# Direct parts of an interaction network: summed over d once a tile, or added up over a block and summed once

## What was changed

Layers 0 and 1: tile 0 of a block is not summed; at tile 1 VectorE adds the two buffers into `block_sum_10`, and at tiles 2 and 3 adds one more. Layer 2: ScalarE writes tile 0's part straight into `block_sum_2`, and VectorE adds the other three. `logits` sums the two totals over d. The counts of the semaphores follow, and ScalarE's write of tile 0 waits for the totals of the block before to be summed.

```diff
--- before.py
+++ after.py
@@ -62,6 +62,7 @@
 HID1, HID2 = 512, 256
 GATHERS = (AHEAD, TURNED_FIRST - AHEAD, FIELDS - TURNED_FIRST)
 STORES = 16 * 3
+SUMS_2 = TILES - 1
 
 
 def first_field(k):
@@ -259,8 +260,8 @@
 
         direct_10 = sb("direct_10", [P, 2, COLS])
         direct_2 = sb("direct_2", [P, COLS])
-        tile_sums_10 = sb("tile_sums_10", [P, TILES, P])
-        tile_sums_2 = sb("tile_sums_2", [P, TILES, P])
+        block_sum_10 = sb("block_sum_10", [P, COLS])
+        block_sum_2 = sb("block_sum_2", [P, COLS])
         logit_10 = sb("logit_10", [P, P])
         logit_2 = sb("logit_2", [P, P])
         wt1_10 = sb("wt1_10", [P, HID1])
@@ -593,11 +594,15 @@
                 nc.scalar.activation(direct_10[0:HALF, q % 2, :], z_of(q)[HALF:P, :], ACT.Relu,
                                      bias=bias[1][HALF:P, :]).then_inc(z_evac[1], 1)
 
-            def direct_all(tile, q, contracted):
+            def direct_all(i, q, contracted):
                 act.wait_ge(product_used, contracted)
-                if not (isinstance(tile, int) and tile == 0):
-                    act.wait_ge(summed_2, tile)
-                nc.scalar.activation(direct_2[:, :], z_of(q)[:, :], ACT.Relu, bias=bias[2][:])\
+                if q == 0:
+                    if not is_first(i):
+                        act.wait_ge(logits_ready, i)
+                elif not (is_first(i) and q == 1):
+                    act.wait_ge(summed_2, SUMS_2 * i + (q - 1))
+                to = block_sum_2 if q == 0 else direct_2
+                nc.scalar.activation(to[:, :], z_of(q)[:, :], ACT.Relu, bias=bias[2][:])\
                     .then_inc(z_evac[2], 1)
 
             def evac_h1(i, stored):
@@ -645,7 +650,7 @@
                         if next_zeroth:
                             stack(tile + 1)
                         if not (first and q == 0):
-                            direct_all(tile - 1, q - 1, number(i, first_layer[0]))
+                            direct_all(i if q > 0 else i - 1, (q - 1) % TILES, number(i, first_layer[0]))
                         if q == 1 and not first:
                             evac_h2(i - 1)
 
@@ -681,7 +686,7 @@
             with act.Fori(1, BLOCKS - 1) as i:
                 work(i)
             work(BLOCKS - 1, last=True)
-            direct_all(TILES * BLOCKS - 1, TILES - 1, number(BLOCKS - 1, LAST[-1][-1]) + 1)
+            direct_all(BLOCKS - 1, TILES - 1, number(BLOCKS - 1, LAST[-1][-1]) + 1)
             evac_h1(BLOCKS - 1, BLOCKS)
             evac_h2(BLOCKS - 1)
             evac_y(BLOCKS - 1)
@@ -757,23 +762,22 @@
 
                 dve.wait_ge(z_evac[0], TILES * i + q + 1)
                 dve.wait_ge(z_evac[1], TILES * i + q + 1)
-                nc.vector.tensor_reduce(tile_sums_10[:, q, :],
-                                        direct_10[:, q % 2, :].rearrange("p (d b) -> p b d", b=P),
-                                        AX.X, ALU.add).then_inc(summed_10, 1)
+                before = direct_10[:, 0, :] if q == 1 else block_sum_10[:, :]
+                nc.vector.tensor_add(block_sum_10[:, :], before, direct_10[:, q % 2, :])\
+                    .then_inc(summed_10, 2 if q == 1 else 1)
 
             def sum_2(i, q):
                 dve.wait_ge(z_evac[2], TILES * i + q + 1)
-                nc.vector.tensor_reduce(tile_sums_2[:, q, :], direct_2[:, :].rearrange("p (d b) -> p b d", b=P),
-                                        AX.X, ALU.add).then_inc(summed_2, 1)
+                nc.vector.tensor_add(block_sum_2[:, :], block_sum_2[:, :], direct_2[:, :]).then_inc(summed_2, 1)
 
             def logits(i):
 
                 dve.wait_ge(summed_10, TILES * (i + 1))
-                dve.wait_ge(summed_2, TILES * (i + 1))
+                dve.wait_ge(summed_2, SUMS_2 * (i + 1))
                 if not is_first(i):
                     dve.wait_ge(h1_ready, i)
-                for out, sums in ((logit_10, tile_sums_10), (logit_2, tile_sums_2)):
-                    last = nc.vector.tensor_reduce(out[:], sums[:, :, :].rearrange("p q b -> p b q"), AX.X, ALU.add)
+                for out, sums in ((logit_10, block_sum_10), (logit_2, block_sum_2)):
+                    last = nc.vector.tensor_reduce(out[:], sums[:, :].rearrange("p (d b) -> p b d", b=P), AX.X, ALU.add)
                 last.then_inc(logits_ready, 1)
 
             dve.wait_ge(pair_loaded, 16 * 2 * BANDS)
@@ -790,13 +794,15 @@
                         dve.wait_ge(pair_loaded, 16 * 2 * BANDS * (tile + 2))
                         dve.wait_ge(stack_ready, tile + 2)
                         make(i, next_zeroth)
-                    if q > 0:
+                    if q > 1:
                         sum_2(i, q - 1)
-                    elif not first:
+                    elif q == 0 and not first:
                         sum_2(i - 1, TILES - 1)
                         logits(i - 1)
+                    if q == 1 and not first:
                         dve.wait_ge(logits_ready, i)
-                    sum_10(i, q)
+                    if q > 0:
+                        sum_10(i, q)
                     dve.wait_ge(xk_ready[2], tile + 1)
                     make(i, second_layer)
 
```

## The program it belongs to

```python
for idx, (W, b) in enumerate(params):
    z = jnp.einsum('bhd,bkd,hks->bsd', x0, xk, W) + b[None, :, None]
    z = jax.nn.relu(z)
    if idx != n_layers - 1:
        half = z.shape[1] // 2
        xk = z[:, :half, :]
        direct.append(z[:, half:, :])
    else:
        direct.append(z)
logit = jnp.sum(jnp.concatenate(direct, axis=1), axis=-1)
...
h = jnp.concatenate([z, dense_ctx], axis=1)
h = jnp.maximum(h @ W_top1 + b_top1, 0.0)
h = jnp.maximum(h @ W_top2 + b_top2, 0.0)
y = h @ W_top3
```

## The kernel as it stood

| | |
|---|---|
| time, median of three runs | 2587.69 us (2586.69 to 2588.95) |
| profiled execution: its time, its span | 2588.73 us, 2586.9 us |
| granted TensorE clock, mean | 0.997 of full speed |
| TensorE matmul busy | 2476.9 us (96%) |
| VectorE busy | 2244.9 us (87%), 2042 instructions |
| GpSimd busy | 2130.7 us (82%) |
| ScalarE busy | 1293.9 us (50%) |
| chain that ended last | PE 81%, DMA 10%, DVE 2%, POOL 2%, issue 2%, SPq 2%, ACT 1% |

### One profiled run, no edit

How to read it: one execution, slowest core, us unless ns; L and a number is a source line. 1 busy time by engine, 2 the same in 40 slices (tenths; PEclk the granted TensorE clock), 3 DMA queues, 4 the chain that set the end, 5 groups by cost and what they waited for, 6 DMA issues and landing times.

```text
span 2586.9 us, 32534 instructions
## 1 busy us (share of the span) xinstructions
PE 2476.9 (96%) x8896; PEld 1597.8 (62%) x8896; DVE 2244.9 (87%) x2042; ACT 1293.9 (50%) x1504; POOL 2130.7 (82%) x1303
## 2 busy tenths in 40 slices
PE   0599999999999999999999999999999999999998
PEld 0366666666666666666666666666666666666665
DVE  1599989899888989989899888989989899888986
ACT  1255545445455555545545455545545545455543
POOL 6698888888887888889888888988889888886654
PEclk9999999999999999999999999999999999999999
DMA  4757657566666647657566666647656666666631
GB/s 90 174 197 223 185 161 218 150 203 212 160 194 206 187 157 221 191 156 214 153 205 207 171 188 205 197 144 220 202 150 209 164 201 200 186 179 199 213 126 72
DMA packets 122575, 471.44 MB, mean 182 GB/s; under 512 B 26091, under 2 KB 58030, under 8 KB 82291
## 3 DMA queue, kind: packets, MB, share of 16 engines
q1 hardware_dynamic: 93520, 461.35, 58.6%
q0 software_dynamic: 19968, 5.15, 2.3%
q10 hardware_dynamic: 9059, 4.60, 0.7%
HBM read 463.34 MB, written 7.61 MB: 182 GB/s over the span
## 4 chain that ended last, share of the span: by engine, by line
PE 81%; DMA 10%; DVE 2%; POOL 2%; issue 2%; SPq 2%; ACT 1%; DVEq 0%; POOLq 0%; ACTq 0%
PE z_bank L864 31%; PE z_bank L840 15%; PE z_bank L877 15%; PE z_bank L879 14%; DMA x_bcast<-x0t_scratch 8%; PE xk L832 3%; PE side L896 2%; POOL gathered_x L434 2%; DMA x_stack<-x0t_scratch 1%; PE side L904 1%; DVE split_products L728 1%; DVE products L728 1%; ACT product_hi L574 1%; DMA x0t_scratch<-hid 0%; ACT direct L593 0%
## 5 line engine op out<-in xcount | busy, mean ns | idle before, releaser
L442 POOL TENSOR_TENSOR product_lo<-products,product_hi 128x1024 fp32r<-128x1024 f32 (+1 forms) x640 | 1522.6, 2397 | 288.0 <-ACT product_hi L574 276.4
L728 DVE TENSOR_TENSOR products<-xk,x_bcast 128x1024 f32<-128x1024 f32 x1024 | 1210.8, 1211 | 97.2 <-DMA x_bcast<-x0t_scratch 54.1
L574 ACT CAST product_hi<-products 128x1024 fp32r<-128x1024 f32 (+1 forms) x640 | 672.0, 1050 | 868.9 <-DVE products L728 839.5
L864 PE MATMUL z_bank<-products,w_whole 128*128 128x512 f32 (+2 forms) x2176 | 1026.0, 594 | 3.9 <-DVE products L728 3.7
L877 PE MATMUL z_bank<-product_hi,w_hi 128*128 128x512 f32 (+1 forms) x1920 | 853.9, 454 | 31.4 <-ACT product_hi L574 31.1
L840 PE MATMUL z_bank<-product_lo,w_hi 128*128 128x512 f32 (+1 forms) x1920 | 727.8, 460 | 2.2 <-POOL product_lo L442 2.2
L434 POOL DMA_INDIRECT gathered_x<-in_tbl,ids_now x624 | 601.9, 965 | 143.6 <-issue 129.3
L879 PE MATMUL z_bank<-product_hi,w_lo 128*128 128x512 f32 (+1 forms) x1792 | 704.7, 393 | 0.0
L864 PEld LDWEIGHTS z_bank<-products,w_whole 128*128 128x128 f32 (+2 forms) x2176 | 405.8, 189 | 313.8 <-issue 265.6
L840 PEld LDWEIGHTS z_bank<-product_lo,w_hi 128*128 128x128 f32 (+1 forms) x1920 | 355.6, 189 | 227.7 <-issue 129.5
L877 PEld LDWEIGHTS z_bank<-product_hi,w_hi 128*128 128x128 f32 (+1 forms) x1920 | 361.9, 189 | 189.3 <-issue 79.9
(11 more groups left out here) (34 smaller groups left out, 536.8 us busy)
## 6 DMA issues: line engine op xcount, KB each, us to landing
x_bcast<-x0t_scratch SPq DMA_DIRECT2D x256, 1024.0 KB, 9.6
x_pair<-x0t_scratch SPq DMA_DIRECT2D x128, 546.0 KB
x_bcast<-x0t_scratch SPq DMA_DIRECT2D x64, 768.0 KB
x_pair<-x0t_scratch SPq DMA_DIRECT2D x64, 468.0 KB
x_bcast<-x0t_scratch SPq DMA_DIRECT2D x64, 256.0 KB
x_stack<-x0t_scratch SPq DMA_DIRECT2D x192, 78.0 KB
gathered_x<-in_tbl,ids_now POOLq DMA_INDIRECT x624, 7.9
x0t_scratch<-x0t SPq DMA_DIRECT2D x16, 256.0 KB
```

What stands on the lines that cost most here:

```text
L442: nc.gpsimd.tensor_tensor(product_lo[0:r, at, 0:group.n, :], product_of(i, group, group.c, group.n), product_hi[0:r, at, 0:group.n, :].bit ...
L574: nc.scalar.copy(product_hi[0:r, at, 0:group.n, :], product_of(i, group, group.c, group.n))\
L728: last = nc.vector.tensor_tensor(product_of(i, group, c, n), a.unsqueeze(1).broadcast_to([r, n, COLS]), b, ALU.mult)
L864: last = nc.tensor.matmul(z_now, w_whole[0:r, place[which, c], :], product_of(i, group, c, 1)[:, 0, :], start=(c == 0), stop=(ends and lat ...
```

## Timing with the edit

Change in run time: +3.3%.

The changed kernel takes 2673.32 us (median of four runs, 2672.45 to 2674.25) against 2587.19 us for the kernel before beside it: ratio 1.0332, 95% interval 1.0315 to 1.0350. It is 86.1 us slower. The forecast was 2586.8 us, "within 0.2%".

What follows compares the result with a forecast made beforehand. The prediction took TensorE to bound the kernel, with VectorE running ahead; 0.4 us saved at the end and perhaps 0.5 us of TensorE's small waits gave 2587.7 - 0.9 = 2586.8 us, between 2582.5 and 2589.5.

Steps and rivals of the forecast that it cites:

- within 0.2%: The predicted outcome class for the whole kernel, given chance 0.88, against 0.09 for faster and 0.03 for slower.
- Only the end of the run is on the path, 0.4 us less: Behind the last contraction, one reduction of 1.05 us becomes an addition of about 0.65 us, 0.4 us less.
- TensorE sets the time, and VectorE runs ahead: Where the change acts, TensorE bounds the time; VectorE stands still 140.6 us in all waiting for ScalarE's direct part.
- VectorE saves 70 to 75 us: 128 reductions (134.2 us) go and 96 additions come; the saving, 4.5 us a block, becomes longer VectorE waits.
- 58 to 65 forecast: Total VectorE time in us of the 96 new additions, taken from other shapes at 0.61 and 0.68 us each.
- The strongest way to slower: the additions hold up GpSimd's subtractions, 62 us in all: SBUF additions delay GpSimd's subtractions by 0.65 us each; a sixth reaches TensorE, giving 2598 us; chance of slower 0.03.
- The new waits of ScalarE are for work long finished: ScalarE's waits for the previous block's totals are for work VectorE finished most of a tile earlier.
- the 0.9 us faster that were forecast: Whole-kernel gain: 0.4 us at the end and perhaps 0.5 us of TensorE's small waits, 2587.7 to 2586.8 us.

## Afterwards

### Why the prediction was wrong

The main cause of the 86.1 us is not in the sums. The change removed three instructions of VectorE ahead of its loop over the blocks, and with that the loop came to lie over one more 8192-byte piece of its program. With three idle instructions put back ahead of the loop, the changed kernel took 2589.7 us instead of 2673.3, beside 2585.3 for the kernel before; with three waits taken out of the kernel before, and every sum left alone, that took 2662.9 us instead of 2585.3.

- **The path of the loss.** At each of the 13 returns VectorE's sequencer jumps back and runs its next instruction some 6.4 us later (0.3 us before), runs three, and goes on with vector work only after a second halt: VectorE is empty for up to 8.2 us. Over the 13 returns the jump back came every 161.3 us ((2497.0 - 399.8) / 13) and every 154.8 us before ((2412.3 - 399.4) / 13), so a block took 6.5 us more, and 13 of them 84 us. On TensorE the span's growth of 84.7 us is 53.3 us of waiting for products, 28.3 us of longer busy time and 3.0 us of waiting for GpSimd. In one such turn it waited 4.1 us for the first product and then ran at a granted clock of 0.50 for about 3 us.
- **Only the end of the run is on the path, 0.4 us less.** This is the step that failed. The sum counted operations, waits and transfers, each from a row, and put the return of the loop at nothing, as if code were always there; 13 returns cost some 84 us. The instruction queue of the kernel before (15 packets in the whole run, none between 402 and 2290 us) was the only sign that the loop's code stayed loaded. What would become of that with a program a few instructions shorter, the sum did not ask.
- **TensorE sets the time, and VectorE runs ahead.** Right of the kernel before, and also of the changed sums: with the loop placed as before, they leave TensorE busy for 96% of the span, as it was. But the lead was too short: it was used up about 5 us after VectorE's last product, and the pause was 8.2 us.
- **VectorE saves 70 to 75 us.** Wrong in size. The 128 reductions took 134.2 us; the 96 additions take 81.8 + 21.9 + 11.1 = 114.8 us in place of the 58 to 65 forecast, so 19.4 us are saved (6.5 us with the loop placed as before). An addition alone takes 0.68 to 0.69 us, close to the 0.61 to 0.68 taken from other shapes; those of layer 2 wait behind GpSimd.
- **The strongest way to slower: the additions hold up GpSimd's subtractions, 62 us in all.** Those were not held: GpSimd's 128x1024 subtraction took 2397 ns, 2398 before, and it was the additions that waited. GpSimd did lose time elsewhere, 11.2 us in its gathers (601.9 us before, 613.1 after): 41 of the 624 took 1.23 to 1.25 us, all of them beside a layer 2 addition, and none did so before.
- **The new waits of ScalarE are for work long finished.** With the loop placed as before, all of these waits cost, together with the held additions, the 4.4 us that are left.
- **What the change is worth by itself.** With the loop placed as before it is 0.18% slower (0.09 to 0.28%), not the 0.9 us faster that were forecast; that this lies within 0.2% does not bear the forecast's reason out. TensorE's wait for GpSimd's low parts grew from 2.2 to 5.2 us over the run, with the loop placed as before too, which is the nearest row; the longer gathers are a likely reason, but no run tried it. What makes up the rest of the 4.4 us stays open.

### What to carry to other kernels

When a change of a looped program moves the time and the rows of work do not explain it, look at the engine's idle time put down to "issue" at the loop's turn and at the packets of the instruction queue: 15 before and 80 after pointed to the cause here. Test it by putting a few idle instructions ahead of the loop, before crediting or blaming the change; otherwise a comparison of two versions also compares where their loops lie. Where a loop is only a little longer than a whole number of pieces, as here (266 instructions, pieces of 128), its place is worth choosing: three instructions ahead of it took the changed kernel from 2673.3 to 2589.7 us.

### What the runs showed of the hardware

**The code of a loop over four pieces of 8192 bytes is loaded again at each turn.** VectorE's loop of 267 instructions, where it fits into three such pieces, drew two packets on queue 14 at its first return (400.7 and 400.8 us) and none in the other 12; three instructions earlier it lies in four, and the kernel with the same sums drew 66 packets more (the changed kernel 65), five a turn. At one turn of the changed kernel, with the jump back at 1045.0 us, they began at 1046.8, 1049.5, 1054.6, 1059.5 and 1127.8 us, and one took 0.3 us. While the first three came, the 16 DMA engines were busy with the broadcast loads (a share of 1.01 at 409 GB/s from 1052 to 1054 us), but the fourth came 4.9 us after the third, and from 1056 us on the share was 0.32 and less; what sets these intervals was not tried. The Trainium skill (Runtime: NRT & Kernel Launch, section Instruction fetch mechanics) says that a taken branch whose target lies outside the two pages held makes the sequencer fetch that page before it goes on, and the 6.4 us after the jump agree. It gives pages of 16 KiB, and there the measurement differs: the packets on queue 14 were 8 KiB, and VectorE's sequencer, which halts at a piece's end after the jump, did so at two places 128 instructions apart when the loop was moved back by three instructions and on by 122 (2662.9 and 2639.2 us). A loop of 267 instructions, more than two such pieces, drew no packet in 12 returns, so more than two of them were held.

**An addition of two SBUF operands waits for GpSimd's subtraction.** Timelines of VectorE and of GpSimd in the changed kernel, two cases:

```profile
1032.28 1.75 DVE L771 TENSOR_TENSOR block_sum<-block_sum,direct 128x512 f32<-128x512 f32 x1
...
1150.53 3.05 DVE L771 TENSOR_TENSOR block_sum<-block_sum,direct 128x512 f32<-128x512 f32 x1
```

```profile
1031.07 2.40 POOL L443 TENSOR_TENSOR product_lo<-products,product_hi 117x1024 fp32r<-117x1024 f32 x1
...
1150.65 2.37 POOL L443 TENSOR_TENSOR product_lo<-products,product_hi 117x1024 fp32r<-117x1024 f32 x1
```

The additions end at 1034.03 and 1153.58 us, and GpSimd's subtractions at 1033.47 and 1153.02: 0.56 us later both times; of the 48 additions of layer 2, 42 took longer than 0.8 us, and each of them ended 0.55 to 0.56 us after a subtraction. VectorE's products and subtractions with one operand in PSUM kept their 1.21 us beside the same GpSimd work. The Trainium skill (SBUF — State Buffer, section SBUF: two separate sides) describes the port pair that VectorE and GpSimd share as an exclusive lock held for the whole instruction, taken by a VectorE operation with two SBUF inputs against a GpSimd operation that reads SBUF; the trace agrees, with up to 3.05 us for an addition of 0.69. In the second case the addition's record begins 0.12 us ahead of the subtraction's and it waited all the same.

**GpSimd's gathers are longer beside such an addition.** GpSimd's gathers over the whole run, before and after, and one of them right behind the first subtraction shown:

```profile
L434 POOL DMA_INDIRECT gathered_x<-in_tbl,ids_now x624 | 601.9, 965 | 143.6 <-issue 129.3 <-POOL ids_now L429 2.6
```

```profile
L435 POOL DMA_INDIRECT gathered_x<-in_tbl,ids_now x624 | 613.1, 983 | 143.9 <-issue 131.5 <-POOL ids_now L430 2.6
```

```profile
1033.62 1.24 POOL L435 DMA_INDIRECT gathered_x<-in_tbl,ids_now  x1 [0.16 <-issue]
```

Both kernels with additions show 983 ns, and the three with reductions 964 to 967.
